# A decoder layer on eight cores: key fills of the first batch put ahead of its value fills, with loads and evictions reordered to match

**Profiler page.** One profiled execution on the slowest core, in us unless ns is written; L12 is line 12 of the kernel. 1 busy time (PEld: TensorE's weight loads), 2 busy tenths in 40 slices (PEclk: granted clock), 3 DMA queues, 4 the chain that ended last, 5 costly groups with the idle time before them and its releaser, 6 DMA issues.

```text
span 240.7 us, 6560 instructions; the slowest of 8 cores (234.6 to 240.7 us)
## 1 busy us (share of the span) xinstructions
PE 220.5 (92%) x2625; PEld 169.6 (70%) x2625; DVE 173.5 (72%) x315; ACT 152.9 (64%) x375; POOL 139.0 (58%) x135
## 2 busy tenths in 40 slices
PE   7399896999999979999999988988997999999993
PEld 3288444564577646766666656887787999999993
DVE  1758797388746457487897877899383989899443
ACT  2759699998484416788998988889132496333000
POOL 5079934425037005567886867669499745504992
PEclk9979999999999999999999999999799999999999
DMA  6999794406933991478496940001798044550001
GB/s 176 310 270 323 263 313 138 146 31 225 208 53 81 136 205 48 72 197 136 171 231 104 354 162 3 3 3 41 187 338 276 3 172 147 217 174 3 0 3 68
DMA packets 11802, 36.03 MB, mean 150 GB/s; under 512 B 4018, under 2 KB 7858, under 8 KB 8826
## 3 DMA queue, kind: packets, MB, share of 16 engines
q1 hardware_dynamic: 11772, 35.62, 52.9%
HBM read 30.14 MB, written 0.42 MB: 127 GB/s over the span
## 4 chain that ended last, share of the span: by engine, by line
PE 58%; DVE 12%; ACT 10%; DMA 9%; POOL 4%; issue 4%; SPq 1%; ACTq 0%; DVEq 0%; POOLq 0%
PE psum L1294 46%; DMA raw<-xqkv_w 5%; DMA raw<-qkv_w 4%; POOL P_lo L618 3%; DVE negm L1133 3%; PE psum L1495 3%; ACT probs L745 2%; PE psum L1553 2%; ACT wx_hi L665 2%; PE psum L1521 2%; ACT P L856 1%; DVE ew_lo L902 1%; ACT P_hi L854 1%; DVE wqkv_lo L902 1%; POOL att L612 1%
## 5 line engine op out<-in xcount | busy, mean ns | idle before, releaser
L618 POOL TENSOR_TENSOR P_lo<-P,P_hi 128x400 f16<-128x400 f32 (+1 forms) x48 | 50.9, 1070 | 33.6 <-ACT P L856 33.5
L1294 PE MATMUL psum<-nT_hi,ew_lo 128*128 128x100 f16 (+1 forms) x384 | 68.2, 224 | 0.0
L1294 PE MATMUL psum<-nT_lo,ew_hi 128*128 128x100 f16 (+1 forms) x384 | 68.2, 224 | 0.0
L1294 PE MATMUL psum<-nT_hi,ew_hi 128*128 128x100 f16 (+1 forms) x384 | 68.1, 224 | 0.0
L902 DVE SCALAR_TENSOR_TENSOR ew_lo<-raw,ew_hi 128x512 f16<-128x512 f32 x64 | 49.6, 824 | 0.1
L665 ACT ACTIVATE ew_hi<-raw 128x512 f16<-128x512 f32 x64 | 37.2, 633 | 11.0 <-DMA raw<-expert_w 10.1
L1294 PEld LDWEIGHTS psum<-nT_hi,ew_hi 128*128 128x128 f16 x384 | 38.1, 99 | 0.1
L1294 PEld LDWEIGHTS psum<-nT_lo,ew_hi 128*128 128x128 f16 x384 | 38.1, 99 | 0.1
L1294 PEld LDWEIGHTS psum<-nT_hi,ew_lo 128*128 128x128 f16 x384 | 38.1, 99 | 0.0
L632 POOL TENSOR_TENSOR acc<-acc,tmp 128x400 f32<-128x400 f32 (+1 forms) x15 | 24.3, 1623 | 20.5 <-DVE tmp L1025 18.8
L1133 DVE TENSOR_REDUCE negm<-psum 100x1 f16<-100x722 f32 x32 | 28.9, 908 | 8.6 <-PE psum L1495 8.1
(11 more groups left out here) (165 smaller groups left out, 510.9 us busy)
## 6 DMA issues: line engine op xcount, KB each, us to landing
raw<-expert_w SPq DMA_DIRECT2D x16, 1024.0 KB, 6.9
raw<-xqkv_w SPq DMA_DIRECT2D x3, 1024.0 KB, 10.2
raw<-ctx SPq DMA_DIRECT2D x4, 722.0 KB, 9.5
KS<-k_hi SPq DMA_DIRECT2D x16, 180.5 KB, 4.7
raw<-qkv_w SPq DMA_DIRECT2D x2, 1024.0 KB, 11.6
KS<-k_lo SPq DMA_DIRECT2D x8, 180.5 KB, 5.8
raw<-qkv_w SPq DMA_DIRECT2D x2, 512.0 KB, 6.3
raw<-out_w SPq DMA_DIRECT2D x1, 1024.0 KB, 6.8
```

The costliest lines, as they stand in the source:

```text
L618: pool.tensor_tensor(P_lo[r][0:m, 0:HB * T], P32[n % len(P32)][0:m, :], P_hi[r][0:m, 0:HB * T], ALU.subtract).then_inc(p_los, 1)
L1294: mm = pe.matmul(dst, a, b, start=(n == 0), stop=(n == 3 * KD - 1), skip_group_check=parts > 1)
```

**Timings so far.**

- time, three runs: 241.61 us median (241.16 to 242.09)
- the profiled execution: 240.7 us span on its slowest core, core 1 (its cores: 234.6 to 240.7 us)
- busy, of 240.7 us: TensorE 220.5 (92%), VectorE 173.5 (72%), ScalarE 152.9 (64%), GpSimd 139.0 (58%)
- chain that ended last: TensorE 58%, VectorE 12%, ScalarE 10%, DMA 9%, GpSimd 4%, issue 4%
- DMA: 36.03 MB, mean 150 GB/s

**Computes.**

```python
# x: 16 x 100 x 512, ctx: 16 x 722 x 512, all float32; 16 heads of 32
x = x + self_attention(layernorm(x))        # logits minus softplus(decay_alpha[h]) * |i - j|, softmax, projection with bias
x = x + cross_attention(layernorm(x), ctx)  # k, v = ctx @ W_qkv; 722 keys per sequence, softmax, projection with bias
h = layernorm(x)                            # 16 experts, router softmax, the top 6 of 16, renormalised
x = x + sum_over_e(gate[:, e] * (h @ expert_w[e])) / max(sum(gate), 1e-10) + 1e-10 * sum(top_p)
```

**Patch.** The work is the same but for eight idle products on TensorE. What differs is order and division: all eight key fills of the first sequence run before any of its value fills (`FILL_AT`), and the fills of the second sequence are dealt out anew. The exponentials of a score group are cut in two halves with an eviction between them; on VectorE the lo parts of the key weights come ahead of the second group's maxima, and evictions between the later maxima. Half of the decay bias is written by VectorE instead of GpSimd. The value weights of self-attention are split in two halves between evictions, the first two scores wait for half of the keys each, and the last half of the projection's lo parts moves from ahead of the first maxima of cross-attention to behind them. The loads are issued in another order: 96 and 4 rows of x apart, one third of the bias rows early and the rest, with the router, behind four more pieces, the output weights ahead of the value weights. TensorE runs eight products whose result nobody reads behind the first transposes.

```diff
@@ -50,11 +50,13 @@
 WARM_UP = 20
+WARM_ON = 8
+EVEN = 96
 IDLE_PRODUCTS = 5
...
 PIECES = [("qkv", 0, KD), ("qkv", 1, KD), ("qkv", 2, KD), ("ctx0", 0, KD // 2), ("ctx0", 1, KD // 2), ("xqkv", 1, KD),
-          ("xqkv", 2, KD), ("wo", 0, KD), ("xqkv", 0, KD), ("ctx1", 0, KD // 2), ("expert", 0, KD), ("ctx1", 1, KD // 2),
+          ("wo", 0, KD), ("xqkv", 2, KD), ("xqkv", 0, KD), ("ctx1", 0, KD // 2), ("expert", 0, KD), ("ctx1", 1, KD // 2),
           ("wp", 0, KD)]
@@ -89,12 +91,11 @@
 GATE_SCALE = 4096.0
-POINTS = [f"M{j}" for j in range(HB + 1)] + STEPS
+POINTS = ["F10"] + [f"M{j}" for j in range(HB + 1)] + STEPS
 DEALT = [
-    ("M0", 2, [("K", 4, 0), ("K", 4, 1)]),
-    ("M4", 1, [("K", 5, 0)]),
-    ((0, 0), 2, [("K", 5, 1), ("V", 1, 0), ("K", 6, 0), ("K", 6, 1), ("K", 7, 0), ("K", 7, 1)]),
+    ("F10", 2, [("K", 4, 1), ("K", 5, 0), ("K", 5, 1)]), ((0, 0), 4, [("V", 1, 0)]),
+    ((0, 4), 2, [("K", 6, 0), ("K", 6, 1), ("K", 7, 0), ("K", 7, 1)]),
     ((2, 0), 3, [("V", 1, 1), ("V", 1, 2), ("V", 1, 3), ("V", 1, 4), ("V", 1, 5)]), ((4, 3), KD, [("X", 0)]),
@@ -102,10 +103,11 @@
 for _point, _units in (
-        ("F1", [("K", 0, 0), ("K", 0, 1)]), ("F2", [("K", 1, 0)]), ("F3", [("K", 1, 1)]), ("F4", [("V", 0, 0)]),
-        ("F5", [("V", 0, 1)]), ("F6", [("V", 0, 2)]), ("F7", [("V", 0, 3)]), ("F8", [("V", 0, 4), ("K", 2, 0)]),
-        ("F9", [("K", 2, 1)]), ("F10", [("K", 3, 0), ("K", 3, 1), ("V", 0, 5)])):
+        ("F1", [("K", 0, 0), ("K", 0, 1)]), ("F2", [("K", 1, 0), ("K", 1, 1)]), ("F3", [("K", 2, 0)]),
+        ("F4", [("K", 2, 1)]), ("F5", [("K", 3, 0)]), ("F6", [("K", 3, 1)]), ("F7", [("V", 0, 0)]), ("F8", [("V", 0, 1)]),
+        ("F9", [("V", 0, 2), ("V", 0, 3)]), ("LN2", [("V", 0, 4)]), ("F10", [("V", 0, 5), ("K", 4, 0)])):
     FILL_AT[_point] = [(unit, 0, 1) for unit in _units]
+EARLY = list(FILL_AT)
 for _first, _parts, _units in DEALT:
@@ -121,7 +123,7 @@
     for _unit, _part, _parts in _units:
-        if _part == _parts - 1:
+        if _part == _parts - 1 and _point not in EARLY:
             _at = (POINTS + ["tail1"])[POINTS.index(_point) + 1] if _point in POINTS else _point
@@ -424,6 +426,11 @@
+        def decay_of_head(eng, h):
+
+            return eng.tensor_scalar(decay_bias[:, h // HB, (h % HB) * T:(h % HB + 1) * T], neg_dist[:],
+                                     softplus[:, 0, h:h + 1], None, ALU.mult)
+
         def turn_step(u):
@@ -471,7 +478,8 @@
-            sp.dma_start(X[:], x_in).then_inc(x_ld, 16)
+            sp.dma_start(X[0:EVEN], x_in[0:EVEN]).then_inc(x_ld, 16)
+            sp.dma_start(X[EVEN:T], x_in[EVEN:T]).then_inc(x_ld, 16)
@@ -482,9 +490,12 @@
             load(2)
-            sp.dma_start(rows[:], row_bias).then_inc(rows_ld, 16)
+            sp.dma_start(rows[:, 0:D], row_bias[:, 0:D]).then_inc(rows_ld, 16)
+            for piece in range(3, PIECE["wo", 0] + 1):
+                load(piece)
+            sp.dma_start(rows[:, D:], row_bias[:, D:]).then_inc(late_rows_ld, 16)
             sp.dma_start(router_raw[:], router_w).then_inc(router_ld, 16)
-            for piece in range(3, PIECE["wp", 0] + 1):
+            for piece in range(PIECE["wo", 0] + 1, PIECE["wp", 0] + 1):
                 load(piece)
@@ -553,9 +564,8 @@
             pool.wait_ge(dist_ld, 16)
-            for h in range(H):
-                pool.tensor_scalar(decay_bias[:, h // HB, (h % HB) * T:(h % HB + 1) * T], neg_dist[:],
-                                   softplus[:, 0, h:h + 1], None, ALU.mult).then_inc(decay_set, 1)
+            for h in range(H // 2):
+                decay_of_head(pool, h).then_inc(decay_set, 1)
@@ -587,7 +597,7 @@
             scale_probs(1)
-            pool.wait_ge(rows_ld, 16)
+            pool.wait_ge(late_rows_ld, 16)
             add_bias(ln1, 0, ob_row)
@@ -726,24 +736,27 @@
             qk_out(2)
-            split_piece("qkv", 2)
+            split_half("qkv", 2, 0)
             qk_out(3)
...
             qk_out(4)
+            split_half("qkv", 2, 1)
             qk_out(5)
...
-            def exponentials(m):
+            def exponentials(m, part):
...
                 act.wait_ge(s1_max, m + 1)
-                for h in range(hf * H // 2, (hf + 1) * H // 2):
+                first = hf * H // 2 + part * H // 4
+                for h in range(first, first + H // 4):
                     pr = probs[b][:, h // HB, (h % HB) * T:(h % HB + 1) * T]
                     last = act.activation(pr, pr, ACT.Exp, bias=sm_max[b][:, h:h + 1], accum_out=sm_sum[b][:, h:h + 1])
-                last.then_inc(s1_exp, 1)
+                if part == 1:
+                    last.then_inc(s1_exp, 1)
@@ -758,69 +771,82 @@
                 for unit in EVACUATE_AT.get(point, []):
+                    evacuate_unit(unit)
...
             split_piece("xqkv", 1)
-            exponentials(0)
-            exponentials(1)
-            split_piece("xqkv", 2)
-            evacuate("F1")
+            exponentials(0, 0)
+            exponentials(0, 1)
+            exponentials(1, 0)
+            evacuate_unit(("K", 0, 0))
+            exponentials(1, 1)
+            evacuate_unit(("K", 0, 1))
             turned_probs(0)
-            exponentials(2)
-            evacuate("F2")
+            exponentials(2, 0)
+            evacuate_unit(("K", 1, 0))
+            exponentials(2, 1)
+            evacuate_unit(("K", 1, 1))
             turned_probs(1)
-            exponentials(3)
-            evacuate("F3")
+            exponentials(3, 0)
+            evacuate_unit(("K", 2, 0))
+            exponentials(3, 1)
             attended_hi(0)
-            evacuate("F4")
+            evacuate_unit(("K", 2, 1))
             turned_probs(2)
             split_piece("wo")
-            evacuate("F5")
+            split_half("xqkv", 2, 0)
+            evacuate_unit(("K", 3, 0))
             turned_probs(3)
+            split_half("xqkv", 2, 1)
+            evacuate_unit(("K", 3, 1))
             split_piece("xqkv", 0)
+            evacuate_unit(("V", 0, 0))
+            attended_hi(1)
             split_piece("ctx1", 0)
-            evacuate("F6")
-            attended_hi(1)
+            evacuate_unit(("V", 0, 1))
             split_piece("expert", 0)
-            evacuate("F7")
             for b in range(LB):
                 inverse_std(ln2, b)
+            evacuate_unit(("V", 0, 2))
             for b in range(LB):
                 normalised(ln2, b)
-            evacuate("F8")
+            evacuate_unit(("V", 0, 3))
             for b in range(LB):
...
             split_piece("ctx1", 1)
-            evacuate("F9")
+            evacuate_unit(("V", 0, 4))
             for f in range(KD):
...
             split_half("wp", 0, 0)
-            evacuate("F10")
+            evacuate_unit(("V", 0, 5))
+            evacuate_unit(("K", 4, 0))
             split_half("wp", 0, 1)
@@ -926,7 +952,7 @@
             dve.memset(qx_hi[:], 0.0).then_inc(zeros_set, 1)
-            dve.wait_ge(x_ld, 16)
+            dve.wait_ge(x_ld, 32)
             for b in range(LB):
@@ -950,7 +976,11 @@
             split_piece("qkv", 1)
-            split_piece("qkv", 2)
+            dve.wait_ge(sp_dve, 3)
+            dve.wait_ge(dist_ld, 16)
+            for h in range(H // 2, H):
+                decay_of_head(dve, h).then_inc(decay_set2, 1)
+            split_half("qkv", 2, 0)
             dve.wait_ge(qkb_ld, 16)
@@ -975,12 +1005,15 @@
-            def logits(m):
+            def biased(m):
                 b, hf = m // 2, m % 2
...
                                          in1=decay_bias[:, f, :], op0=ALU.mult, op1=ALU.add).then_inc(s1_t, 1)
+
+            def maxima(m):
+                b, hf = m // 2, m % 2
                 dve.wait_ge(s1_t, m + 1)
@@ -1026,106 +1059,121 @@
                 for unit in EVACUATE_AT.get(point, []):
+                    evacuate_unit(unit)
...
             keys_out(4)
+            split_half("qkv", 2, 1)
             keys_out(5)
...
             v_out(0)
-            dve.wait_ge(decay_set, H)
-            logits(0)
-            logits(1)
+            dve.wait_ge(decay_set, H // 2)
+            biased(0)
+            maxima(0)
+            dve.wait_ge(decay_set2, H // 2)
+            biased(1)
+            split_piece("xqkv", 1)
             v_out(1)
-            split_piece("xqkv", 1)
+            maxima(1)
             invert_sums(0)
-            logits(2)
-            logits(3)
+            biased(2)
+            evacuate_unit(("K", 0, 0))
+            maxima(2)
             invert_sums(1)
-            evacuate("F1")
-            split_piece("xqkv", 2)
+            biased(3)
+            evacuate_unit(("K", 0, 1))
+            maxima(3)
+            evacuate_unit(("K", 1, 0))
             invert_sums(2)
-            evacuate("F2")
+            evacuate_unit(("K", 1, 1))
+            evacuate_unit(("K", 2, 0))
             invert_sums(3)
-            evacuate("F3")
             attended_lo(0)
-            evacuate("F4")
+            evacuate_unit(("K", 2, 1))
             split_piece("wo")
```

(131 more changed lines are left out.)

**Forecast.** TensorE, busy 40.67 of 40.70 us from 40.3 to 81 us, was taken as the bound, so gains lay in its idle time around that stretch. 3.2 + 0.5 + 0.7 - 0.7 = 3.7 us gave 237.9 us, between 235.7 and 240.2.

**After the run.** The kernel now needs 0.67% less time.

The kernel after takes 240.04 us (median) against 241.61 us before. The ratio is 0.9933 (95% interval 0.9907 to 0.9958), so it is 0.7% or 1.6 us faster; 237.9 us had been forecast. The medians of this document are over all executions, the ratios over those alone in which no die ran in its slower state.

What follows compares the result with a forecast made beforehand.

Steps and rivals of the forecast that it cites:

- the term for the key weights' low parts: Ahead of 40.3 us: TensorE's 0.6 us wait for these parts counted as fully gained, within the 3.2 us.
- The wait of 1.9 us for the first key eviction: Ahead of 40.3 us: TensorE's longest wait, put down to ScalarE's order; all 1.9 us counted as gained.
- The wait for self-attention's keys: Ahead of 40.3 us: TensorE's 0.7 us wait for these keys counted as fully gained, within the 3.2 us.
- The wait for the first maxima of cross-attention: TensorE waited 1.5 us for these maxima; with wop_lo no longer preceding them on VectorE, 0.7 us counted as gained.
- the idle products: In the 4.1 us from 11.5 us: they may hold the clock up; 0.5 of 1.7 us counted as gained.
- The 0.7 us set against the gain: Value fills wait for weights split behind ScalarE's exponentials and key evictions; expected to cost TensorE 0.7 us.
- The rival for a slower time: ScalarE reaches the value weights 5.3 us behind TensorE, giving 242.5 us; any slower outcome had chance 0.07.

**Why the direction was right and the size was not.**

**The step that failed** is the term for the key weights' low parts. The prediction counted the 0.6 us that TensorE had waited for them ahead of the first key fill as gained, since VectorE would compute them ahead of the second group's maxima. It looked at VectorE's queue alone, and put what GpSimd runs at that time at nothing. In the new place these four instructions, each reading two operands from SBUF, run while GpSimd subtracts the context's low parts, which also read SBUF. The first key fill needs both. On three of eight cores one GpSimd instruction grew from 1.56 to 4.4 to 4.8 us, and on the other five VectorE's four grew from 2.49 to 3.9 to 4.2 us. So TensorE waited for 0.5 to 2.0 us in front of the fill, 1.15 us on the mean core, where it had waited for 0.6 to 1.1 us (0.75) before: the gain of 0.6 us became a loss of 0.4 us on the mean core and of 1.4 us on the slowest. The trace of the kernel before had a sign of it: on the three cores where the tail of GpSimd's work reached into VectorE's four instructions by 0.4 to 0.6 us, these took 2.75 to 2.98 us instead of 2.49.

**The main cause of the small gain is this collision over SBUF between VectorE and GpSimd, and it is worth about 1.6 us of 241.6.** With one of VectorE's two operands taken from PSUM, and all else alike, neither engine was stretched, TensorE was busy for the whole of 30 to 40 us on all eight cores, and the ratio to before was 0.9868 (0.9849 to 0.9886) instead of 0.9933 (0.9907 to 0.9958): 0.65% of 241.6 us. With GpSimd's reads left out it was 0.9855 (0.9833 to 0.9876). With the low parts put back behind the maxima, the rest of the change kept, it was 0.9895 (0.9876 to 0.9913), which points the same way: that one part of the change is likely a loss where it stands. The Trainium skill, "SBUF — State Buffer", section "Who interferes with whom", says it in one sentence: "A DVE instruction with two SBUF inputs contends with a GpSimd instruction that reads SBUF". The traces agree: 4.64 us against 1.57 with the PSUM operand.

**The clock added to it.** In the profiled execution TensorE's granted clock fell after the 2 us without work on two of the three cores where GpSimd lost: 0.72 on the mean of 34.1 to 40.3 us on the slowest core, 0.50 from 36 to 38 us, which is the lower of its two levels, 1.2 GHz. The first two key fills took 5.53 us there and the next two 3.69, so 1.8 us went to the clock, on the core that sets the time. In the three runs that took the collision away or most of it, the clock was 1.00 over 30 to 40 us on all cores. As an estimate for the mean core, 1.15 us of waiting and 1.8 us on two of eight cores make 1.6 us, as much as the PSUM operand got back.

**The other terms held in the main.** The wait of 1.9 us for the first key eviction, which stood behind ScalarE's exponentials and value weights, was gone on all eight cores. It had been 0.2 to 1.9 us over the cores, 1.0 on the mean, so the slowest core, from which it was priced, showed more than the others. Of the 5.78 us of exponentials named as its cause, only the last 1.2 us passed with the first key fill finished: that fill ran from 33.88 to 35.9 us. The wait for self-attention's keys fell from 0.7 to 0.2 us. The wait for the first maxima of cross-attention, with VectorE's projection weights no longer ahead of them, fell from 1.5 to 0.7 us, a gain of 0.8 where 0.7 had been counted.

With the idle products the clock from 11.5 to 15.6 us was 1.00 on six cores, where it had been 0.50 to 0.66 on all eight; on the other two TensorE had first waited for 2.3 and 3.1 us for a load, the clock was at 0.50 from 10 us, and the idle products ran mostly at that level. No run leaves the idle products out alone. On the slowest core most of what they saved went into waiting, as forecast: 1.3 us for an eviction that stood on ScalarE behind the high parts of the next weights. The 0.7 us set against the gain, for value fills waiting on their weights, did not come: from 40.3 to 83.7 us TensorE had no gap. Without the collision the change brings 3.2 us (1.32% of 241.5), and 3.7 had been forecast. That the two are close does not confirm the terms one by one, as they were read on the slowest core and some erred upwards, others downwards.

**The rival for a slower time,** ScalarE reaching the value weights 5.3 us too late, did not happen: on the slowest core their last high part was done at 55.9 us, the first value fill started at 56.9, and TensorE never stopped for it.

What stays open is why the engines take precedence as they do. But the traces show where each one loses. In the kernel after and in the run with half a key fill back in the loop, on all sixteen cores, GpSimd lost where VectorE's first instruction was recorded 0.47 to 0.87 us after the start of the GpSimd instruction that was running, and VectorE lost where it came 0.89 to 1.33 us after it. No run varies this offset by itself. Putting half a key fill back into the main loop, with the loop's fills dealt as before, did not help (0.9985, 0.9959 to 1.0011), so the part of the change that deals the later fills anew is not where the gain went.

**What to carry to other kernels.**

Before an instruction is moved earlier on VectorE, look at what GpSimd runs in the new place: if both read SBUF, and VectorE's with two operands, one can hold up the other, as here by 0.4 to 3.2 us, and a consumer that waits for both gets the later one. Where one of VectorE's operands came from PSUM, neither was held up. A wait that the profile puts down to "issue" is then read from the consumer's program: list all that it waits for, and compare the end of each with its start (here GpSimd's end at 34.01 and TensorE's start at 34.11 us). Read such a stretch on all cores, since the loser differed from core to core and the time is that of the slowest.

**What the runs showed of the hardware that was not expected.**

- The loser of the collision can lose by much more than one instruction of the other engine. On the slowest core, core 7, GpSimd's instruction is recorded from 27.86 us, ahead of VectorE's first at 28.59, and still it ended only at 32.50, after all four of VectorE's (28.59 to 31.08), which were not slowed at all. The same page of the Trainium skill, "SBUF — State Buffer", section "SBUF: two separate sides", has whichever instruction starts first hold the ports while the other blocks; by the recorded starts it was the other way round on cores 0, 6 and 7, and the measurement decides here, with the reserve that a recorded start need not be the moment when the ports are taken. On the other five cores the trace fits that order: VectorE's first instruction took 0.77 to 1.03 us, ending after the GpSimd instruction that was running, and the next GpSimd instruction and VectorE's second then took 2.0 us each.
- Where VectorE lost, the loss was about one GpSimd instruction: its four low parts of the key weights took 3.9 to 4.2 us instead of 2.49, and one of GpSimd's context low parts 2.0 instead of 1.56.
- Two cores with the same 1.99 us of idle time fell to a clock of 0.83 over 30 to 40 us, and a third, core 6, stayed at 1.00, as did the four cores with the same idle time in the run with half a key fill back in the loop.
